# Four LoRA, quantized and attention layers on one core: transposes of the probabilities in three runs per unit, and a new order of a period on four engines

### Which function is being tuned?

```python
x = x + L0(x)   # linear + LoRA
x = x + L1(x)   # linear + LoRA
x = x + L2(x)   # 4-level quantized linear + LoRA
x = x + L3(x)   # paged attention, below; x is (8, 128, 512)

q = einsum(x, Wq).reshape(8, 128, 32, 128)   # 32 query heads
k = einsum(x, Wk).reshape(8, 128, 8, 128)    # 8 key heads
v = einsum(x, Wv).reshape(8, 128, 8, 128)
q, k = rope(rmsnorm(q), pos), rope(rmsnorm(k), pos)
k_all = concatenate([k_cache[block_table], k])   # 512 + 128 keys
v_all = concatenate([v_cache[block_table], v])
scores = where(valid, q @ k_all.T * 128**-0.5, -1e30)
o = softmax(scores) @ v_all
return o.reshape(8, 128, 4096) @ Wo.T
```

### What does the change do?

The five `turn_probs` of a unit and the transposes of q and k stand in three runs on TensorE (0 and 1; k, 2 and 3; q and 4) where they stood in five. The orders of the other three engines are changed too: `p_high(…, 4)` and the last softmax go to the head of ScalarE's next period, `w_high` and `k_high` forward, `v_high` and `v_low` of a unit come one period later, `k_low` takes another place in GpSimd's order, and `inverse` comes a period later.

```diff
--- before.py
+++ after.py
@@ -925,13 +925,13 @@
 
             pool.memset(power[:, :], -0.5).then_inc(S["ready"], 1)
             pool.wait_ge(S["ready"], 1)
-            for j in range(-1, PERIODS):
+            for j in range(-2, PERIODS):
                 q_sum(j)
+                k_low(j)
                 q_scales(j)
                 normal(j + 1)
-                v_low(j)
+                v_low(j - 1)
                 w_low(j)
-                k_low(j + 1)
 
         @block.scalar
         def _(act):
@@ -1023,24 +1023,24 @@
                     copy(w_split[:, 0, lo:hi], w_first[:, lo:hi]).then_inc(S["w0_hi"], 1)
 
             def period(j):
+                p_high(j - 2, 4)
+                softmax(j - 1, 3)
                 k_squares(j + 1)
+                w_high(j)
                 v_new_high(j + 1)
-                v_high(j)
+                v_high(j - 1)
                 o_high(j - 2)
                 p_high(j - 1, 0)
-                w_high(j)
-                softmax(j, 0)
                 p_high(j - 1, 1)
                 k_high(j + 1)
+                softmax(j, 0)
                 softmax(j, 1)
+                new_k_high(j + 1)
                 p_high(j - 1, 2)
-                new_k_high(j + 1)
                 q_squares(j + 1)
                 p_high(j - 1, 3)
                 softmax(j, 2)
                 q_high(j + 1)
-                p_high(j - 1, 4)
-                softmax(j, 3)
 
             w0_high(range(0, C))
             period(-1)
@@ -1151,25 +1151,25 @@
                 project_kv(j + 1)
                 score(j, 0)
                 attend(j - 2, 4)
+                project_q(j + 1, 0, 1)
                 turn_probs(j - 1, 0)
                 turn_probs(j - 1, 1)
-                project_q(j + 1, 0, 2)
+                project_q(j + 1, 1, 2)
                 score(j, 1)
+                project_q(j + 1, 2, C)
                 output(j - 2, 0)
-                project_q(j + 1, 2, 3)
-                turn_probs(j - 1, 2)
-                project_q(j + 1, 3, C)
                 attend(j - 1, 0)
                 score(j, 2)
                 turn_k(j + 1)
+                turn_probs(j - 1, 2)
+                turn_probs(j - 1, 3)
                 output(j - 2, 1)
                 attend(j - 1, 1)
-                turn_probs(j - 1, 3)
                 score(j, 3)
+                attend(j - 1, 2)
                 output(j - 2, 2)
                 turn_q(j + 1)
                 turn_probs(j - 1, 4)
-                attend(j - 1, 2)
                 attend(j - 1, 3)
                 output(j - 2, 3)
 
@@ -1272,20 +1272,20 @@
                 o_low(j - 2)
                 p_low(j - 1, 0)
                 mask_max(j, 1)
-                add(j - 2, 0)
                 p_low(j - 1, 1)
                 rope_q(j + 1)
+                add(j - 2, 0)
                 mask_max(j, 2)
+                p_low(j - 1, 2)
                 add(j - 2, 1)
                 new_k_low(j + 1)
-                p_low(j - 1, 2)
                 p_low(j - 1, 3)
                 mask_max(j, 3)
                 add(j - 2, 2)
                 q_low(j + 1)
                 p_low(j - 1, 4)
                 add(j - 2, 3)
-                inverse(j)
+                inverse(j - 1)
 
             w0_low(range(0, C))
             period(-1)
```

### What did one profiled run look like?

The page is one execution under the profiler, slowest core; times in us unless marked ns, Lnnn a source line. Parts: engine busy times, 40 slices in busy tenths (PEclk is TensorE's granted clock), DMA queues, the critical chain, the costliest instruction groups (busy, mean ns, idle before and its releaser), DMA issues.

```text
span 1300.7 us, 22734 instructions
## 1 busy us (share of the span) xinstructions
PE 1210.0 (93%) x6848; PEld 1040.6 (80%) x6848; DVE 1016.5 (78%) x2042; ACT 824.9 (63%) x2233; POOL 561.6 (43%) x688
## 2 busy tenths in 40 slices
PE   3995628999999999999999999999999999999997
PEld 1884418888888888888888888888888888888875
DVE  2999517778888888888888888888888888887775
ACT  3121217777777777777777777777777777766663
POOL 3932245444444444444444444444444444433330
PEclk9997759999999999999999999999999999999998
DMA  8587737773333333333333333333333333323310
GB/s 232 154 277 249 227 105 204 221 186 97 96 85 89 95 102 103 102 102 102 102 97 98 93 88 87 98 102 102 102 102 102 102 98 97 90 70 76 94 49 25
DMA packets 211352, 152.88 MB, mean 118 GB/s; under 512 B 139357, under 2 KB 180334, under 8 KB 209190
## 3 DMA queue, kind: packets, MB, share of 16 engines
q1 hardware_dynamic: 208902, 136.36, 37.9%
q0 software_dynamic: 2080, 14.87, 3.7%
q10 hardware_dynamic: 256, 0.26, 0.1%
HBM read 145.15 MB, written 39.86 MB: 142 GB/s over the span
## 4 chain that ended last, share of the span: by engine, by line
PE 78%; DVE 2%; DMA 2%; SPq 2%; issue 1%; ACT 1%; POOL 0%; ACTq 0%; DVEq 0%
PE pt L1120 10%; PE po L1054 6%; PE py L1054 5%; PE py L1055 5%; PE py L1056 5%; PE sc L1054 5%; PE sc L1055 5%; PE sc L1056 5%; PE po L1055 4%; PE po L1056 4%; PE pq L1054 4%; PE pq L1056 4%; PE pq L1055 4%; PE pkv L1054 2%; PE pkv L1056 2%; PE pkv L1055 2%
## 5 line engine op out<-in xcount | busy, mean ns | idle before, releaser
L939 ACT ACTIVATE ph<-pt 128x512 fp32r<-128x512 f32 x320 | 189.9, 594 | 116.6 <-PE py L1056 81.5
L1179 DVE TENSOR_TENSOR pl<-pt,ph 128x512 fp32r<-128x512 f32 x320 | 218.6, 683 | 44.4 <-ACT ph L939 43.8
L1258 DVE SCALAR_TENSOR_TENSOR acc<-po,inv_total,acc 128x512 f32<-128x512 f32 x256 | 191.1, 747 | 8.3 <-PE po L1056 6.8
L1054 PE MATMUL sc<-kh,qh 128*128 128x320 f32 x512 | 163.9, 320 | 1.2 <-DVE mx L1188 1.2
L1055 PE MATMUL sc<-kl,qh 128*128 128x320 f32 x512 | 158.7, 310 | 0.0
L1056 PE MATMUL sc<-kh,ql 128*128 128x320 f32 x512 | 158.2, 309 | 0.0
L885 POOL TENSOR_SCALAR k_mean<-sums 128x1 f32<-128x1 f32 x64 | 12.3, 192 | 329.1 <-ACT squares L954 329.1
L1188 DVE CUSTOM_DVE_ANT_0 probs<-sc,mask_u 128x640 f32<-128x640 f32 x128 | 104.7, 818 | 55.5 <-PE sc L1056 55.5
L1188 DVE CUSTOM_DVE_ANT_0 w_first<-sc,mask_u 128x640 f32<-128x640 f32 x128 | 104.8, 818 | 54.1 <-PE sc L1056 54.1
L1054 PE MATMUL po<-w_split,oh 128*128 128x512 f32 x256 | 114.5, 447 | 10.4 <-DVE ol L1179 7.6
L917 POOL TENSOR_TENSOR vl<-v_raw,vh 128x512 fp32r<-128x512 f32 x64 | 82.8, 1293 | 93.0 <-ACT vh L939 93.0
(11 more groups left out here) (174 smaller groups left out, 3383.4 us busy)
## 6 DMA issues: line engine op xcount, KB each, us to landing
x_unit<-x_parts SPq DMA_DIRECT2D x64, 512.0 KB, 3.6
kv_batch<-in_pages SPq DMA_DIRECT2D x72, 256.0 KB, 3.3
w_raw_u<-in_w_units SPq DMA_DIRECT2D x56, 320.0 KB, 4.2
mask_u<-mask_rows SPq DMA_DIRECT2D x64, 256.0 KB, 3.2
k_raw<-kv_batch SPq DMA_DIRECT2D x64, 256.0 KB, 5.3
v_raw<-kv_batch SPq DMA_DIRECT2D x64, 256.0 KB, 4.7
kv_batch<-in_pages POOLq DMA_DIRECT2D x56, 256.0 KB, 4.2
x_parts<-parts SPq DMA_DIRECT2D x8, 512.0 KB, 7.5
```

Source lines behind the costliest of these rows:

```text
L939: return act.activation(dst, src, ACT.Copy, **kw)
L1054: pe.matmul(bank, hi, mhi, start=first, stop=False)
L1179: return dve.tensor_tensor(dst, src, hi, ALU.subtract)
L1258: dve.scalar_tensor_tensor(out=acc[:, u % B, :], in0=po[:, :], scalar=inv_total[:, u % 2, h:h + 1], in1=acc[:, u % B, :], op0=ALU.mult, op ...
```

### How long did it take before?

| what | before |
|---|---|
| median of 3 runs | 1305.29 us (1302.57 to 1311.22) |
| profiled execution | 1302.43 us, its span 1300.7 us |
| TensorE busy | 1210.0 us, 93% |
| VectorE busy | 1016.5 us, 78% |
| ScalarE busy | 824.9 us, 63% |
| GpSimd busy | 561.6 us, 43% |
| mean of the DMA traffic | 118 GB/s |
| mean granted TensorE clock | 0.97 |
| TensorE's share of the chain that ended last | 78% |

### What did the forecast say?

TensorE set the pace at 16.96 us a period; a new loop through the loads would take 19.2 us. Over about 62 periods that adds 139 us, less a few from the hidden wait: 1440 us, range 1375 to 1500.

### Faster or slower?

The kernel now needs 5.2% more time.

The changed kernel takes 1375.71 us (median of 4 runs, 1372.58 to 1385.94) against 1308.26 us of the kernel before (median of 4). The ratio is 1.052, its 95% interval 1.046 to 1.057: slower. The profiled execution has a span of 1372.4 us, 71.7 us more than before.

The account below looks back on a forecast made before the run.

Parts of the forecast that it names:

- The cause, as forecast: SyncE's loads: v_high and v_low a period later close a loop v_high, v_low, key load, k_high, 19.2 us against 16.96.
- the length of the new loop: ScalarE and SyncE, per period: 13.1 + 1.3 + 5.3 = 19.7 us, less some 0.5 for closing idle time: 19.2 us.
- Merging runs saves next to nothing: TensorE's transposes: 0.11 us each, eight 1.03 us, four 0.60; only a tail of about 0.17 us, overlapping what follows.
- The hidden wait of the first output: TensorE: first output behind two more q projection pieces hides its wait for o's low half, at best 10 us in all.
- The strongest way to the other side: SyncE's key load is issued early enough, the loop never closes, only the hidden wait counts: 1295 us.

### Why the prediction held in direction and cause, and missed in size

It forecast 1440 us (1375 to 1500) with a slowdown at 0.89; measured were 1375.71 us, at the very edge of the range: two of the four runs (1372.58 and 1374.2 us) lie below it. The forecast slowdown was twice the measured one. That the time fell inside the range at all is luck: it took 23.5 us of loss in the early periods, of which the prediction said nothing.

**The cause, as forecast.** v_high and v_low of a unit were moved one period later. The value load needs v_raw free, so it waits for v_low, and SyncE issues the key load of the next unit behind it, for a k_high that stands in that very period ahead of the softmaxes. In the kernel after, v_high at 750.01 us leads without a gap to k_high at 756.07 us, and the steady period (the median of the last 56, from one k_squares of ScalarE to the next) grows from 16.97 to 17.92 us. Three single edits to the changed kernel, each of which breaks this loop elsewhere, bring the steady period to 16.73 us: v_high and v_low put back (whole kernel 1298.8 us), the key load issued ahead of the value load (1303.4 us), k_high moved behind two softmaxes (1305.0 us, one run). Of the three only the first takes back the early loss too. With only the transposes of the probabilities put back, which makes five runs again, the kernel stays at 1376.1 us (one run). The Trainium skill, on the page "DMA: Bandwidth & Descriptors", section "Anatomy of one DMA — SWDGE (gpsimd) path", says that a semaphore wait before a DMA is served on the sequencer that issues it. The trace agrees for this kernel's hardware queue: SyncE stood 811.9 us in front of the value load, and the key load went out only behind it.

**Step that failed: the length of the new loop.** The prediction added 13.1 us (k_high to the next v_high, as in the kernel before), 1.3 for v_low and 5.3 for the key load, and took off 0.5 for idle time that would close: 19.2 us. The measured loop is 17.81 us in the period shown (k_high at 738.26 us to k_high at 756.07 us). From v_high to k_high it is 6.06 us instead of 6.6: the start of v_low comes 0.70 us behind that of v_high and the key load is issued 0.46 us behind the end of v_low, which the sum had left out, but the key load landed in 3.6 us, not 5.3. From k_high to the next v_high it is 11.75 us instead of 12.6. This is ScalarE in that stretch of a period, before and after (stretch, its length, busy time and instructions, clock, DMA share, GB/s):

```profile
707.63:720.75 13.12, 8.44 (x27) 1.00 0.47 126
```

```profile
738.26:750.01 11.75, 9.85 (x31) 1.00 0.28 87
```

The new order put 1.41 us more work into the stretch (softmax 0 and w_high came in), which the sum had put at nothing, and yet it is 1.37 us shorter, because ScalarE's idle time in it fell from 4.68 to 1.90 us. The prediction had allowed 0.5 us for that. So the steady loss is 0.94 us a period instead of 2.24, 53 us over 56 periods instead of 139 over 62.

**A loop that was not seen.** In four early periods SyncE also copies pages that are needed later, 8 of 256 KB in each, and 9.6 us of issuing them stand between the value load and the w load; w_high was moved ahead of v_high, so v_high waits for the w load (19.9 us over four periods in the trace), and the next value load waits for v_low. Periods 3 to 7, in or just behind which this happens, took 107.3 us instead of 83.8. With the key load issued first they took 100.1 us, and with w_high moved back behind v_high on top of that 84.8 us (one run): the two loops together make all but 1 us of the early loss. This loss hid part of what the prediction had put too high in the steady periods.

The clock fell in these periods too. This is TensorE in periods 3 to 7, before and after:

```profile
210.62:294.37 83.75, 81.60 (x487) 1.00 0.74 204
```

```profile
209.13:316.38 107.25, 92.20 (x487) 0.89 0.55 156
```

The same 487 matmuls kept TensorE busy 10.6 us longer, and it stood idle 12.9 us longer, together the 23.5 us. TensorE was granted the lower of its two clocks (1.2 where 2.4 GHz is full speed) for parts of the stretch: 0.52 of full speed from 235 to 240 us, behind an idle time of 3.51 us. In the round of 21.9 us from one value load to the next that was read from the trace, no link waits for a matmul, so the slow matmuls need not have cost anything of their own there; no run separates the two.

**Merging runs saves next to nothing: right.** With v_high and v_low put back, the steady period is 16.73 us with three runs and 16.75 us with five, about 1 us over the steady stretch. In the kernel before, a run of eight takes 0.79 us from its start to the next matmul's and a run of four 0.36; with the longer step behind each (0.32 and 0.31 us instead of 0.23) that is 0.88 and 0.44 us, twice as much for twice as many.

**The hidden wait of the first output: near in size, by luck.** The prediction put it at 10 us at best, from the 10.4 us that TensorE stood idle ahead of the output's first matmuls in the kernel before. These are eleven waits early and late in the run, and 9.3 us of them are still there with v_high and v_low put back. What is gone is another wait, one in every steady period: that of the weight loads for ol, 21.3 us in 64 waits before and 8.0 us in 4 then. The steady period falls by 0.24 us once the loop is broken, some 14 us over 60 periods; the trace shows 0.19 us of it at the first output. In the changed kernel this wait is down to 6 times as well, but there the load loop sets the period and nothing is gained.

**The strongest way to the other side** was that the loop never closes, 1295 us. That is what the kernel does with v_high and v_low put back: 1298.8 us.

### What carries over to other kernels?

When a consumer of a single load buffer is moved later, follow the issuing queue: every load behind the one that waits for that buffer moves too, and so does each engine that reads those loads at a fixed place in its order. Close the loop on paper (consumer, release, issue, landing, next consumer, and round), and compare it with the period; but take the idle time out of each stretch by engine, since here the new bottleneck squeezed most of it out, and put in the work that the new order moves there. Do the same for the few periods in which a queue has extra work. The steady loop, 4% of the kernel, could be broken at any one link, here by changing the order of two loads or of one copy and two softmaxes; the early loop needed a link of its own.

### What did the runs show of the hardware that was not expected?

The time from issue to landing went with the neighbours in the queue more than with the load. The key load (256 KB) landed in 5.3 us when x, w and the values (512, 320 and 256 KB) had been issued within 1.4 us ahead of it, in 3.6 us with only the value load just ahead, and in 3.2 us when it was issued 3.4 us behind the values (v_high and v_low put back); from the kernel before to the changed one x went from 3.6 to 5.4 us, w from 4.2 to 5.9 and the mask from 3.2 to 6.0, as they now came behind. A landing time read from one order is no constant for another.
